# Attention steps of a macaron block: the turn of the row maxima becomes the last TensorE product of a step, and ScalarE's copies are reordered with it

## The chip, the cores and the metric

The kernel runs on one core of a Trainium2 chip. The metric is the device time of one execution in microseconds. TensorE (PE) does matrix products and turns (transposes), VectorE (DVE) and ScalarE (ACT) work elementwise and empty PSUM, GpSimd (POOL) works on SBUF and starts indirect DMAs, SyncE (SP) starts the other DMAs. Each engine works through its own instructions in order and waits on semaphores.

## The reference

The input is x of 8 batches x 512 tokens x 128 channels. The block is

```
x = x + 0.5 * moe(layernorm(x))
x = x + attention(layernorm(x))
x = x + 0.5 * moe(layernorm(x))
```

```python
# attention: 8 query heads, 4 key/value heads, head size 16
q, k, v = x @ Wq, x @ Wk, x @ Wv           # q and k rotated by position
scores = q k / 4 + head_scale * (q[:3].dir)(k[:3].dir)
allowed = (j <= i) & ((j < 4) | (j >= i - 127))   # window of 128 and 4 sinks
out = softmax(where(allowed, scores, -inf)) @ v
return out @ Wo
```

moe is a top-1 router over 16 experts with a capacity of 320 tokens each; an expert is gelu(tokens @ w1) @ w2 with 512 hidden units.

## The kernel before, in words

The program has five stages one after the other: routing of all batches, the 16 experts, attention with the second routing woven into it, the 16 experts again, and the writing out. The change touches attention alone, from about 160 to 470 us of the profile.

Attention works on tiles of 128 tokens: 8 batches (b = 0 to 7) of 4 tiles, 32 tiles in all. Every engine runs `step(b)` for b from -3 to 7, written out in full, and in it four steps t = 0 to 3. A step has the number k = 4b + t and works at several tiles at once, by distance:

- d = k + 2: `turn_q`, `turn_k` turn the stacked queries and keys, ScalarE copies them to qT and kT (L1016, L1037)
- c = k + 1: `scores` (L711) and `sink_scores` (L723, not for a batch's first tile) give the scores with queries on the partitions; VectorE's `maxima` (L1267 to L1290) takes the row maxima, splits their negatives into three bf16 parts (nm3, semaphore nm_split) and subtracts at the sinks (psd, ps_diff); `turn_max` (L747) turns nm3 into bank 6, and ScalarE copies it into qT's last 12 rows (L1051, nm_copied), then takes the sinks' exponentials (L1057)
- k: `turned_scores` (L737, L740) in two halves, keys on the partitions, with the maxima subtracted through those 12 rows; ScalarE's exponentials write probs (L1024, L1027)
- e = k - 1: `turn_sinks` (L753), ScalarE's `sinks_copy` (L997), `values` in two halves (L772; the second with the sinks, L780); the next step's `sums_copy` (L991) reads them
- f = k - 2: `turn_sums` (L788), VectorE's `output` (L1333, L1336: tile `on`, semaphore o_normed), `turn_out` (L794), ScalarE's `out_copy` (L1003, tile oT), `project` (L799), VectorE's `add` (L1328) into x

PSUM has eight banks. sc[0] and sc[1] take two each and hold the scores and the turned scores. Bank 4 holds the turns of q, k, out and the router; bank 5 the values; bank 6 in turn `turn_sinks`, `turn_sums`, `turn_max`, and `a_turn` or `a_project`; bank 7 the sink scores, `sink_values` (L759, at t = 1), the router's logits and ranks, and `project`. A `Bank` remembers its last user, and `take` makes the next one wait for the engine that reads that one out:

```python
bank6.take(pe, b, nm_copied, lambda b: b * TB + d + 1)
```

The next batches' projection is spread over the steps. At t = 1 VectorE takes the means of batch b + 3 (L1125) and GpSimd the reciprocal deviation (`rstds`, L1437), behind its copy of a tile of v (vaug, L1492) that waits for `values`; at t = 2 VectorE makes the shift (anbias, L1135), and ScalarE normalises batch b + 3 (an, L897); at t = 3 `a_turn` (L676) turns it, and ScalarE copies it (anT, L1066); at t = 0 and 1 `a_project` (L683) makes half of q, k and v of batch b + 2, which `qkv_copy` (L983, L984) copies out and GpSimd's `rope` rotates (L435 to L438). VectorE bends (L1297 to L1303, t = 3) and stacks them (L1312 to L1322, t = 0 and 1).

The second routing of batch b - 1 begins at t = 3: nbias (L1135), ScalarE's xn in two pairs of tiles (L897; the second pair behind `out_copy`), `r_turn` (L550) in bank 4, `r_copy` (L909, xnT); the logits (`r_logit`, L558) follow in the next iteration, at t = 0 (batch b - 2 there), and the ranks (`r_ranks`, L566, L568) at t = 2.

The order within a step is written out by hand, for each engine in its own function. `closing()` drains the last tiles.

Of the kernel before, what the change touches and what calls it, by code (L numbers as in the profile page):

```python
# [150 lines left out]
def macaron(nc, x, Wq, Wk, Wv, Wo, head_scales, head_dirs, gate_w, w1, w2, out):  # L151
# [17 lines left out]
    with ctx:  # L169
# [216 lines left out]
        def has(i, n):  # L386

            return not isinstance(i, int) or 0 <= i < n
# [142 lines left out]
        def _(pe):  # L531
# [269 lines left out]
            def step(b):  # L801
                for t in range(TB):
                    k = b * TB + t
                    c, d, e, f = k + 1, k + 2, k - 1, k - 2
                    tc, td, te = (t + 1) % TB, (t + 2) % TB, (t - 1) % TB
                    be, bd = b + (t - 1) // TB, b + (t + 2) // TB
                    if t == 1 and has(b, B):
                        sink_values(b)
                    if has(c, TILES):
                        scores(c, tc)  # L810
                        if tc:
                            sink_scores(tc, b)
                    if has(e, TILES) and te:
                        turn_sinks(te, be, b)
                    if has(d, TILES):
                        turn_q(d, td, bd, b, t + 2)
                    if has(f, TILES):
                        turn_sums(f, b, t - 2)
                    if has(k, TILES):
                        turned_scores(k, t, 0, has(c, TILES))  # L820
                    if has(e, TILES):
                        values(e, te, 0, be)
                    if has(d, TILES):
                        turn_k(d, td, b, t + 2)
                    if has(k, TILES):
                        turned_scores(k, t, 1, has(c, TILES))
                    if t == 0 and has(b - 2, B):
                        r_logit(b - 2 + B, b, lambda i: i - 2 + B, bank7, b7)
                    if t == 2 and has(b - 2, B):
                        r_ranks(b - 2 + B, b, lambda i: i - 2 + B, bank7, b7)  # L830
                    if has(c, TILES):
                        turn_max(c, b, t + 1)
                    if has(f, TILES):
                        turn_out(f, b, t - 2)
                    if has(e, TILES):
                        values(e, te, 1, be)
                    if t == 3 and has(b - 1, B):
                        r_turn(b - 1 + B, b, lambda i: i - 1 + B, bank4, b4, (b - 1 + B) * TB)
                    if has(f, TILES):
                        project(f, b, t - 2)  # L840
                    if t < 2 and has(b + 2, B):
                        a_project(b + 2, b, t)
                        if t == 1 and isinstance(b, int) and b == -2:

                            warm(5)
                    if t == 3 and has(b + 3, B):
                        a_turn(b + 3, b)
                        if isinstance(b, int) and b < -1:

                            warm(2 if b == -3 else 5)  # L850

            def closing():

# [37 lines left out]
        def _(act):  # L891
# [113 lines left out]
            def step(b):  # L1005
                for t in range(TB):
# [11 lines left out]
                    for h in range(2):  # L1018
# [16 lines left out]
                        if h == 0 and has(d, TILES):  # L1035
                            act.wait_ge(k_turned, d + 1)
                            nc.scalar.copy(kT[0:KR, :, td, :], b4h[0:KR, 0:KV * P].rearrange("r (k q) -> r k q", k=KV)).then_inc(k_copied, 1)  # L1037
                    if has(f, TILES):
                        out_copy(f)
                    if t == 2 and has(b + 3, B):  # L1040
# [5 lines left out]
                            normalise((b + 3) * TB, an, arstd, anbias, a_xn)  # L1046
                    if t == 3 and has(b - 1, B):
                        normalise((b - 1) * TB, xn, rstd[0], nbias, r_xn, (2, 3))
                    if has(c, TILES):
                        act.wait_ge(nm_turned, c + 1)  # L1050
                        nc.scalar.copy(qT[KR:KR + MR, :, :, tc, :].rearrange("r k g q -> r g k q"),  # L1051
                                       b6h[KR:KR + MR, 0:G * P].rearrange("r (g q) -> r g q", g=G).unsqueeze(2).to_broadcast([MR, G, KV, P])).then_inc(nm_copied, 1)
                        if tc:
                            act.wait_ge(ps_diff, b * ST + tc)

                            wait(act, ps_turned, b * ST + tc - 2)
                            nc.scalar.activation(psk[tc % 2][:, :], psd[:].rearrange("p h s -> p (h s)"), ACT.Exp).then_inc(ps_exp, 1)  # L1057
                    if t < 2 and has(b + 2, B):
                        qkv_copy(b + 2, t)
                    if t == 3 and has(b - 1, B):  # L1060
                        r_copy(b - 1 + B)
                    if t == 3 and has(b + 3, B):
                        act.wait_ge(a_turned, b + 4)

                        wait(act, a_qkv, (b + 3) * 2)
                        nc.scalar.copy(anT[:].rearrange("p t c -> p (t c)"), b6[:, :]).then_inc(a_xnT, 1)  # L1066
                    if t == 0 and has(b - 2, B):

                        r_pay(b - 2)
# [484 lines left out]
```

## Time and profile before

| | us |
|---|---|
| median of 3 runs | 584.96 |
| lowest, highest | 583.82, 585.14 |
| the profiled execution | 581.86 |
| its span in the trace | 579.9 |
| busy: TensorE, VectorE, ScalarE, GpSimd | 474.1, 348.6, 315.7, 222.1 |

The profile is of one execution. Its times count from the start of its span. An idle time in square brackets stands before the row's instruction, with what ended it; "x8" is the number of instructions merged in a row. Matmuls overlap their neighbours, so the distance of two starts is what a product costs TensorE, and the second column is how long one lasts or all merged ones together.

### The profile page before, as it was taken

To read this page: it belongs to the slowest core of one execution; us is meant where nothing else is said; L and a number is where in the kernel's file an instruction comes from. 1 tells how busy PE (TensorE), PEld (TensorE's weight loads), DVE (VectorE), ACT (ScalarE), POOL (GpSimd) and SP (SyncE) were. 2 spreads that over 40 slices of the span, in tenths; PEclk is the share of its full clock that TensorE was granted. 3 is DMA by queue.
4 is the path that set the end of the run, shared out by engine and by line. 5 is a ranking of instruction groups with operands and counts; after the bars stand their busy time and mean duration, and the time that the engine had idled before them with its cause. 6 is when DMAs were issued, how large, how long until landed. Compare 5 with 4: busy or idle time off the path is not lost.

```text
span 579.9 us, 11050 instructions
## 1 busy us (share of the span) xinstructions
PE 474.1 (82%) x3092; PEld 314.7 (54%) x3092; DVE 348.6 (60%) x1848; ACT 315.7 (54%) x627; POOL 222.1 (38%) x267
## 2 busy tenths in 40 slices
PE   4445499999274889999899998989899965999991
PEld 3334277777133555566565555656565543777770
DVE  5756223433148778969979799788966563243420
ACT  5345054444134486686777867777686641444440
POOL 2767304545635050410615317152120451054555
PEclk9999999999786699989999999999999986999996
DMA  8911245554236000000000000000000111455540
GB/s 299 329 52 49 72 132 159 181 163 151 78 108 226 0 2 1 20 1 2 19 6 24 16 6 29 6 25 16 28 7 11 41 45 55 134 159 174 158 129 30
DMA packets 44697, 45.59 MB, mean 79 GB/s; under 512 B 4919, under 2 KB 34000, under 8 KB 44616
## 3 DMA queue, kind: packets, MB, share of 16 engines
q1 hardware_dynamic: 40040, 36.79, 20.8%
q0 software_dynamic: 4608, 8.22, 4.1%
q8 instruction: 22, 0.36, 0.3%
q14 instruction: 27, 0.22, 0.1%
HBM read 29.27 MB, written 19.17 MB: 84 GB/s over the span
## 4 chain that ended last, share of the span: by engine, by line
PE 47%; DVE 29%; issue 8%; ACT 6%; DMA 4%; POOL 4%; SPq 1%; POOLq 0%; DVEq 0%; ACTq 0%
PE sc L603 12%; PE b L613 12%; DVE junk L1267 11%; PE b L772 3%; PE sc L711 3%; DMA slots<-pay,slot_i 2%; POOL slots L1447 2%; PE b L683 2%; PE b L592 2%; PE b L627 2%; ACT qT L1051 2%; PE sc L539 1%; ACT xn L897 1%; PE b L780 1%; DVE nrest L1284 1%
## 5 line engine op out<-in xcount | busy, mean ns | idle before, releaser
L1267 DVE CUSTOM_DVE_ANT_0 junk<-sc,cht 128x256 bf16<-128x256 f32 (+1 forms) x256 | 82.2, 386 | 9.2 <-PE sc L711 7.6
L1447 POOL DMA_INDIRECT slots<-pay,slot_i x64 | 63.6, 994 | 37.0 <-issue 20.4
L948 ACT ACTIVATE hT<-sc 128x320 f32<-128x320 f32 x128 | 56.0, 438 | 37.0 <-PE sc L603 26.1
L1492 POOL COPY vaug<-vall 128x64 f32<-128x64 f32 x32 | 8.4, 265 | 176.5 <-PE b L780 113.4
L603 PE MATMUL sc<-enT,w1s 128*128 128x320 f32 x256 | 74.0, 433 | 0.6 <-DVE enT L1230 0.4
L613 PE MATMUL b<-hT,w2s 128*128 128x320 f32 x256 | 73.8, 432 | 0.0
L772 PE MATMUL b<-probs,vaug 128*32 128x256 f32 x448 | 59.8, 386 | 0.0
L1467 POOL DMA_INDIRECT out<-yrow,ytok x40 | 38.9, 973 | 54.3 <-DVE yrow L1240 44.6
L1467 POOL DMA_INDIRECT x<-yrow,ytok x40 | 38.9, 973 | 54.1 <-DVE yrow L1240 44.4
L1024 ACT ACTIVATE probs<-sc 128x1024 f32<-128x1024 f32 x48 | 49.1, 1023 | 17.9 <-PE sc L740 17.9
L603 PEld LDWEIGHTS sc<-enT,w1s 128*128 128x128 f32 x256 | 47.5, 190 | 19.6 <-issue 1.5
L613 PEld LDWEIGHTS b<-hT,w2s 128*128 128x128 f32 x256 | 47.4, 190 | 17.7
L1222 DVE TENSOR_SCALAR en<-rows 128x128 f32<-128x128 f32 (+1 forms) x80 | 22.3, 363 | 55.4 <-DMA rows<-slots 55.3
L955 ACT COPY yT<-b 128x320 f32<-128x320 f32 x32 | 13.6, 426 | 71.8 <-PE b L613 37.4
L737 PE MATMUL sc<-cht 128*128 128x512 bf16 (+1 forms) x128 | 45.0, 358 | 3.0 <-DVE mx L1267 2.2
L1240 DVE SCALAR_TENSOR_TENSOR yrow<-b,rows 128x128 f32<-128x128 f32 x80 | 22.2, 345 | 39.1 <-PE b L627 39.1
L740 PE MATMUL sc<-qT,kT 108*128 108x256 bf16 x224 | 45.0, 274 | 0.0
L1016 ACT COPY qT<-b 96x1024 bf16<-96x1024 bf16 x32 | 32.2, 1007 | 18.7 <-PE b L691 18.7
L539 PE MATMUL sc<-cht 128*128 128x512 bf16 x42 | 15.7, 527 | 28.4 <-DMA slots<-pay,slot_i 16.4
L897 ACT ACTIVATE xn<-xall,nbias,rstd 128x128 f32<-128x128 f32 x64 | 27.2, 485 | 18.8 <-DVE nbias L1135 18.8
L1051 ACT COPY qT<-b 12x1024 bf16<-12x1024 bf16 x32 | 32.2, 1005 | 1.7 <-PE b L747 1.0
L711 PE MATMUL sc<-kT,qT 96*128 96x256 bf16 (+1 forms) x256 | 32.5, 274 | 0.7 <-ACT kT L1037 0.7
(162 smaller groups left out, 943.5 us busy)
## 6 DMA issues: line engine op xcount, KB each, us to landing
w1s<-in_L_ffn_w SPq DMA_DIRECT2D x32, 256.0 KB, 3.1
w2s<-in_L_ffn_w SPq DMA_DIRECT2D x32, 256.0 KB, 2.7
slots<-fresh SPq DMA_DIRECT2D x16, 330.0 KB, 4.7
rows<-slots SPq DMA_DIRECT2D x16, 330.0 KB, 3.4
xall<-in_L_attn_x SPq DMA_DIRECT2D x8, 256.0 KB, 3.9
xall<-x SPq DMA_DIRECT2D x8, 256.0 KB, 2.6
out<-xall SPq DMA_DIRECT2D x8, 256.0 KB, 2.2
slots<-pay,slot_i POOLq DMA_INDIRECT x64
```

The lines of the kernel that those rows point to most:

```text
L603: mm(hid[f], w1s[a][:, P * f:P * (f + 1)], enT[:, :, HALF * a:HALF * (a + 1)], start=True, stop=True).then_inc(e_hid, 1)
L613: last = mm(yps[a], w2s[a][:, f, :], hT[a][:, f, :], start=(f == 0), stop=(f == FC - 1))
L711: last = mm(bank[:, g, lo:2 * P], qT[0:KR, j, g, t, :], kT[0:KR, j, t - 1:t + 1, :] if t else kT[0:KR, j, t, :], start=(g == 0), stop=(g = ...
L737: mm(bank[:, lo:], identb, tab16["turned_window"].rearrange("p (b q) -> p b q", b=2)[:, lo:].unsqueeze(2).to_broadcast([P, 2 - lo, G, P]), ...
L740: last = mm(bank[:, kb], kT[:, j, t - 1 + kb, :], qT[:, j, :, t, :], start=False, stop=(kb == 1), skip_group_check=True)
L772: last = mm(b5[2 * HD * j:2 * HD * (j + 1), 0:G * P], vaug[:, t - 1 + kb, j, :], probs[t % 2][:, j, kb].rearrange("p g q -> p (g q)"), sta ...
L948: nc.scalar.activation(hT[a][:, f, :], hid[f], ACT.Gelu_apprx_tanh).then_inc(e_gelu, 1)
L1024: nc.scalar.activation(probs[t % 2][:, 2 * h:2 * h + 2].rearrange("p j b g q -> p j (b g q)"), sc[h][:], ACT.Exp).then_inc(st_exp, 1)
L1051: nc.scalar.copy(qT[KR:KR + MR, :, :, tc, :].rearrange("r k g q -> r g k q"), b6h[KR:KR + MR, 0:G * P].rearrange("r (g q) -> r g q", g=G). ...
L1267: ins = v.tensor_tensor_reduce(junk[:, H // 2 * h + i, lo:], sc[h][:, i // G, 2 * P * (i % G) + lo:2 * P * (i % G + 1)], tab16["window"][: ...
L1447: gp.indirect_dma_start(out=slots_d[phase], out_offset=bass.IndirectOffsetOnAxis(ap=slot_i[s][:, t:t + 1], axis=0), in_=pay[s][:, t, :], i ...
L1467: gp.indirect_dma_start(out=to, out_offset=bass.IndirectOffsetOnAxis(ap=ytok[u][:, c:c + 1], axis=0), in_=yrow[u][:, c, :], in_offset=None ...
```

## The change

On TensorE `turn_max` moves from the front of a step's last part to its very end. `a_turn` and `a_project` move to the front of that part, then come the second half of `values`, `turn_out`, `r_turn` and `project`; `values` is now ahead of `turn_out`. On ScalarE the copies of anT and of q, k and v move from the end of the step to the place ahead of `out_copy`, and `r_copy` to the place behind the router's second pair of normalisations, ahead of the copy of the maxima. VectorE, GpSimd and SyncE keep their order. No instruction is added or taken out; the waits of the banks follow the new order.

```diff
--- before.py
+++ after.py
@@ -828,26 +828,26 @@
                         r_logit(b - 2 + B, b, lambda i: i - 2 + B, bank7, b7)
                     if t == 2 and has(b - 2, B):
                         r_ranks(b - 2 + B, b, lambda i: i - 2 + B, bank7, b7)
-                    if has(c, TILES):
-                        turn_max(c, b, t + 1)
+                    if t == 3 and has(b + 3, B):
+                        a_turn(b + 3, b)
+                        if isinstance(b, int) and b < -1:
+
+                            warm(2 if b == -3 else 5)
+                    if t < 2 and has(b + 2, B):
+                        a_project(b + 2, b, t)
+                        if t == 1 and isinstance(b, int) and b == -2:
+
+                            warm(5)
+                    if has(e, TILES):
+                        values(e, te, 1, be)
                     if has(f, TILES):
                         turn_out(f, b, t - 2)
-                    if has(e, TILES):
-                        values(e, te, 1, be)
                     if t == 3 and has(b - 1, B):
                         r_turn(b - 1 + B, b, lambda i: i - 1 + B, bank4, b4, (b - 1 + B) * TB)
                     if has(f, TILES):
                         project(f, b, t - 2)
-                    if t < 2 and has(b + 2, B):
-                        a_project(b + 2, b, t)
-                        if t == 1 and isinstance(b, int) and b == -2:
-
-                            warm(5)
-                    if t == 3 and has(b + 3, B):
-                        a_turn(b + 3, b)
-                        if isinstance(b, int) and b < -1:
-
-                            warm(2 if b == -3 else 5)
+                    if has(c, TILES):
+                        turn_max(c, b, t + 1)
 
             def closing():
 
@@ -1035,6 +1035,13 @@
                         if h == 0 and has(d, TILES):
                             act.wait_ge(k_turned, d + 1)
                             nc.scalar.copy(kT[0:KR, :, td, :], b4h[0:KR, 0:KV * P].rearrange("r (k q) -> r k q", k=KV)).then_inc(k_copied, 1)
+                    if t == 3 and has(b + 3, B):
+                        act.wait_ge(a_turned, b + 4)
+
+                        wait(act, a_qkv, (b + 3) * 2)
+                        nc.scalar.copy(anT[:].rearrange("p t c -> p (t c)"), b6[:, :]).then_inc(a_xnT, 1)
+                    if t < 2 and has(b + 2, B):
+                        qkv_copy(b + 2, t)
                     if has(f, TILES):
                         out_copy(f)
                     if t == 2 and has(b + 3, B):
@@ -1046,6 +1053,7 @@
                             normalise((b + 3) * TB, an, arstd, anbias, a_xn)
                     if t == 3 and has(b - 1, B):
                         normalise((b - 1) * TB, xn, rstd[0], nbias, r_xn, (2, 3))
+                        r_copy(b - 1 + B)
                     if has(c, TILES):
                         act.wait_ge(nm_turned, c + 1)
                         nc.scalar.copy(qT[KR:KR + MR, :, :, tc, :].rearrange("r k g q -> r g k q"),
@@ -1055,15 +1063,6 @@
 
                             wait(act, ps_turned, b * ST + tc - 2)
                             nc.scalar.activation(psk[tc % 2][:, :], psd[:].rearrange("p h s -> p (h s)"), ACT.Exp).then_inc(ps_exp, 1)
-                    if t < 2 and has(b + 2, B):
-                        qkv_copy(b + 2, t)
-                    if t == 3 and has(b - 1, B):
-                        r_copy(b - 1 + B)
-                    if t == 3 and has(b + 3, B):
-                        act.wait_ge(a_turned, b + 4)
-
-                        wait(act, a_qkv, (b + 3) * 2)
-                        nc.scalar.copy(anT[:].rearrange("p t c -> p (t c)"), b6[:, :]).then_inc(a_xnT, 1)
                     if t == 0 and has(b - 2, B):
 
                         r_pay(b - 2)
```

## Rows read from the trace of the kernel before

**Rows 1.** Busy time by stage, one middle iteration; columns: stretch, length, busy us (instructions), granted clock, DMA share, GB/s

```profile
297.70:333.40 35.70, 32.84 (x280) 20.91 (x281) 31.14 (x172) 26.85 (x51) 13.49 (x18) 1.00 0.05 16
```

**Rows 2.** Timeline of TensorE, 312 to 350 us; columns: start, us, line, operation, idle before

```profile
312.88 1.10 PE L683 MATMUL b<-wqkv,anT 128*128 128x256 f32 x4 [0.63 <-ACT qT L1051]
...
313.82 1.04 PE L711 MATMUL sc<-kT,qT 96*128 96x256 bf16 x8
...
320.04 0.19 PE L566 MATMUL b<-onehot,cht 128*128 128x64 bf16 x1 [0.72 <-DVE psd L1290]
...
320.49 0.27 PE L747 MATMUL b<-cht,nm 128*12 128x128 bf16 x2 [0.16 <-DVE on L1336]
...
320.69 0.33 PE L794 MATMUL b<-cft,on 128*128 128x128 f32 x1
...
320.95 1.06 PE L772 MATMUL b<-probs,vaug 128*32 128x256 f32 x8
...
322.57 0.49 PE L799 MATMUL b<-wo,oT 128*128 128x128 f32 x2
...
322.90 0.61 PE L711 MATMUL sc<-kT,qT 96*128 96x128 bf16 x8
...
323.34 0.27 PE L753 MATMUL b<-cft,psk 128*32 128x128 f32 x1
...
331.54 1.04 PE L711 MATMUL sc<-kT,qT 96*128 96x256 bf16 x8
...
336.42 1.04 PE L558 MATMUL b<-gwT,xnT 128*128 128x16 f32 x8 [0.24 <-DVE psd L1290]
...
341.09 1.05 PE L711 MATMUL sc<-kT,qT 96*128 96x256 bf16 x8
```

**Rows 3.** Timeline of ScalarE, 312 to 350 us

```profile
311.73 1.01 ACT L1051 COPY qT<-b 12x1024 bf16<-12x1024 bf16 x1
...
321.05 0.27 ACT L1003 COPY oT<-b 128x128 f32<-128x128 f32 x1 [0.67 <-PE b L794]
...
322.12 1.00 ACT L1051 COPY qT<-b 12x1024 bf16<-12x1024 bf16 x1
...
323.40 0.37 ACT L991 COPY ou<-b 128x256 f32<-128x256 f32 x1
...
329.07 0.89 ACT L897 ACTIVATE xn<-xall,nbias,rstd 128x128 f32<-128x128 f32 x2
```

**Rows 4.** Timeline of VectorE, 312 to 350 us

```profile
313.73 0.76 DVE L1135 SCALAR_TENSOR_TENSOR anbias<-amv,arstd 128x4 f32<-128x4 f32 x1
...
331.03 0.29 DVE L1328 TENSOR_TENSOR xall<-b,xall 128x128 f32<-128x128 f32 x1 [1.51 <-PE b L799]
...
332.17 0.42 DVE L1267 CUSTOM_DVE_ANT_0 junk<-sc,cht 128x256 bf16<-128x256 f32 x1 [0.85 <-PE sc L711]
```

**Rows 5.** Timeline of GpSimd, 298 to 350 us

```profile
311.97 0.44 POOL L1492 COPY vaug<-vall 128x64 f32<-128x64 f32 x1 [6.16 <-PE b L772]
```

**Rows 6.** Timeline of TensorE, first iterations, 158 to 262 us

```profile
195.90 2.05 PE L683 MATMUL b<-wqkv,anT 128*128 128x256 f32 x4 [1.23 <-ACT qT L1051]
...
206.87 1.10 PE L683 MATMUL b<-wqkv,anT 128*128 128x256 f32 x4 [1.60 <-ACT qT L1051]
...
248.09 0.27 PE L747 MATMUL b<-cht,nm 128*12 128x128 bf16 x2 [1.15 <-DVE on L1336]
```

**Rows 7.** Busy time by stage, two short stretches of the first iterations; columns as in rows 1

```profile
204.00:208.00 4.00, 2.40 (x17) 1.40 (x16) 3.49 (x18) 2.64 (x4) 2.59 (x4) 1.00 0.00 0
...
250.00:252.00 2.00, 2.00 (x16) 1.81 (x15) 0.85 (x6) 1.33 (x3) 1.21 (x2) 0.55 0.00 0
```

**Rows 8.** Timeline of TensorE, last iterations, 400 to 484 us

```profile
425.55 0.61 PE L711 MATMUL sc<-kT,qT 96*128 96x128 bf16 x8
...
433.60 0.60 PE L711 MATMUL sc<-kT,qT 96*128 96x256 bf16 x4
...
470.72 0.49 PE L799 MATMUL b<-wo,oT 128*128 128x128 f32 x2 [0.35 <-ACT oT L1003]
```

## Prediction, made before the change was run

> **What bounds the kernel now.** I read four views: the busy time by stage, the timelines of TensorE, ScalarE, VectorE and GpSimd over one whole iteration of the attention loop, the chain of waits, and the timelines of the first and last iterations. In a middle iteration TensorE is busy 32.84 of 35.70 us and VectorE 31.14 [rows 1]; neither alone sets the pace. The iteration's four steps begin with their scores at 313.82 (t=2), 322.90 (t=3), 331.54 (t=0) and 341.09 (t=1) and it repeats every 35.68 us [rows 2]: the steps last 9.08, 8.64, 9.55 and 8.41 us. The chain of waits runs on VectorE from the maxima of t=1 (341.7) through t=2 to the shift of t=3, then over ScalarE's normalisation and TensorE into the scores of t=0, then VectorE again until TensorE's router logits (336.42), then TensorE until 341. So t=1 and t=2 are VectorE's, t=3 and t=0 end on TensorE: VectorE waits 1.51 us for the projection and 0.85 us for the scores [rows 4], while TensorE stands for little more than the 0.24 us ahead of the logits [rows 2]. TensorE work that moves inside t=1 and t=2 buys nothing; any new wait in t=3 or t=0 is paid in full.
>
> **What the edit does to each engine.** No instruction is added or removed and no DMA moves; the order changes on two in-order engines. turn_max still costs 0.20 us of TensorE (320.49 to 320.69), turn_out 0.26, values and the sink products 1.62 (320.95 to 322.57), project 0.33 [rows 2]. What changes is what stands between a product and the copy that its successor waits for.
>
> *(a) Bank 6.* turn_max is followed in the same bank by turn_sinks and turn_sums of the next step. ScalarE's copy of the maxima takes 1.00 us (322.12) [rows 3]. Before, 2.4 us of products stood between turn_max and turn_sinks, plus the scores. Now only the scores do: 0.44 us at t=3 (322.90 to 323.34), about 1.08 with the sink scores elsewhere. turn_max ends 0.07 us after the scores may start; 0.03 us later the copy starts, 1.00 us later it ends, and TensorE follows 0.14 us behind (the copy of 311.73 ends at 312.74, its reader starts at 312.88 [rows 2, 3]); 0.03 us, the time in which ScalarE follows TensorE (turn_out ends at 321.02, oT's copy starts at 321.05), is the lower bound. So turn_sinks stands at 1.14 to 1.25 us after the scores' start: a stall of 0.8 us at t=3 and 0.1 to 0.2 at t=0 and t=2. Behind it ScalarE's queue holds the sink exponentials and the sums copy (323.40 is 1.28 us after the maxima's copy began [rows 3]), then the sink copy; turn_sums waits for that, and the turned scores begin 2.3 us after the scores instead of 1.50 at t=3, 2.45 instead of 2.25 at t=0. If the scores did cover the copy, this term would be nothing.
>
> *(b) turn_out now stands right ahead of project.* The copy between them was hidden by values. TensorE waited 0.35 us for it where nothing stood between [rows 8]; with the 0.07 us by which the turn outlasts its slot that is 0.42 us at each of t=0 and t=2. At t=1 VectorE hides it.
>
> *(c) t=3: ScalarE's queue.* out_copy comes after anT's copy and waits for turn_out, which is now behind the 1.62 us of values; the second pair of normalisations (0.89 us, 329.07 [rows 3]) is behind out_copy, and r_turn needs them. Before, they ran under values. Counting from t=3's scores at 0: turned scores begin 2.3 (a) and end, with values' first half and turn_k between their halves (3.1 us as before), 5.4 to 5.5, a_turn 6.0, values 7.6, turn_out ends 7.95, out_copy 8.24, second normalised tile 9.03, r_turn 9.27, project 9.5, turn_max 9.7. Step t=3 goes from 8.64 to 9.7: +1.07 us, in which (a) is contained. Its bounds: 0.8, if every handover takes 0.03 instead of 0.14 us, and 1.3, if the normalisations start 0.2 us later than I place them.
>
> *(d) t=0.* The logits (336.42) still start when VectorE's sink difference is done, 4.88 us after the scores [rows 2], so (a) costs nothing there. Then a_project 0.95, values 1.62, turn_out 0.26, (b) 0.42, project, turn_max; the next sink_values waits for VectorE's addition after project (about 0.3 us after turn_max; earlier it was long done). Together +0.74 us. a_project does not gain: it now waits for `on` (o_normed) in bank 6, which turn_max waited for before.
>
> *(e) t=1.* a_project no longer waits 0.63 us for the maxima's copy (312.88 [rows 2]); VectorE hides this in full. But values come later: a_project starts when turn_max did (310.74 in the frame of [rows 2]) and takes 0.94 us, the first-tile values 0.56 and 0.07 of overhang, so they end at 312.31, not 311.83, and GpSimd's vaug copy (311.97 [rows 5]) waits for them, its rstd behind it, VectorE's anbias (313.73 [rows 4]) behind that. VectorE's maxima start up to 0.45 us later. I take 0.4, near the upper row, since GpSimd is a plain queue; the lower bound is 0. The anbias row lasts 0.76 us for four elements a partition, beside the rope's first product on GpSimd. The Trainium skill (SBUF — State Buffer, Who interferes with whom) has a VectorE instruction with two SBUF inputs block on a GpSimd one that reads; by that it would stay at 0.76 behind the rope's first product and the shift be 0.44, without it the shift could shrink to nothing.
>
> *(f) t=2.* Values run behind the ranks, whose wait of 0.72 us for the sink difference (320.04 [rows 2]) stays. (b) costs 0.42, of which 0.16 us replaces the wait at 320.49: the scores of t=3 start 0.28 us later.
>
> Iterations b=2, 3, 4: 0.74 (t=0) + 0.4 (t=1) + 0.28 (t=2) + 1.07 (t=3) = 2.5 us each, 7.5. b=5 has no shift to wait for and no a_turn, and TensorE's t=1 saves 0.28 (0.63 less (b)): 2.0. In b=6 t=3 is shorter, 8.05 us [rows 8], and TensorE bounds them: t=1 +0.2, t=2 +0.7 ((a) 0.25 and (b) 0.42), t=3 +1.2, together 2.1. b=7: 0.2 + 0.2 + 0.7, and in its last step no scores cover the copy: 1.2 us for it, 0.3 for the sink copy, 0.8 for the router turn, 2.3; together 3.4.
>
> **What is gained.** In the first iterations a_project stood behind turn_max: waits of 1.23 and 1.60 us for the maxima's copy [rows 6]. Both vanish; turn_max waits for the qkv copies instead, which are short. I take 2.6 of the 2.83 (bounds 0 and 2.83). b=0: t=2 fills a wait for `on`, 0.3, t=3 loses 1.35: -1.55. b=1: t=0 +0.76; t=2 fills the wait of 1.15 us at 248.09 [rows 6], net -0.7 with (b) and (e); t=3 +1.07, less 0.77 if the low clock after that wait does not come back [rows 7]: +0.36. Together -1.2 us.
>
> **Sum.** -1.2 + 7.5 + 2.0 + 2.1 + 3.4 = +13.8 us. On the profiled execution (581.86, span 579.9) that is 595.7; it lies 3.10 under the median of the runs, 584.96, so I forecast 584.96 + 13.8 = 598.8. The expert phases before and behind attention are untouched.
>
> **Rivals.**
> 1. *The clock falls too.* In 250 to 252 the granted clock was 0.55, that is, nearly all at 1.2 GHz, some 2 us after TensorE had stood for 1.15 [rows 6, 7]; the half clock there costs 0.9 us. The new order puts 0.42 and 0.8 us of standing within 2.5 us around t=3's scores, and 0.9 us at r_turn. Against it: 1.60 us of standing before 206.87 did not lower it (1.00 from 204 to 208 [rows 7]), and in [rows 1] it is 1.00. One drop in each of nine or ten steps gives 8 to 10 us: 607.
> 2. *The stalls are half hidden.* If ScalarE and TensorE shift against each other so that the sink turn's stall reaches no later product, (a) and the shift (e) go: some 1.2 us less in each of seven iterations, 598.8 - 8.4 = 590.
> 3. *Faster.* The edit fills TensorE's waits for the maxima: 0.16 and 0.25 for `on` and 0.63 for the copy per iteration, 1.04 in five of them, 5.2, plus 3.8 in the first two: 584.96 - 9.0 = 576. It decides if the maxima's copy (1.0 us) fits under the scores in every step, and the router's normalisations don't hang on out_copy. For it: TensorE is the busiest engine. Against it: at t=3 the scores are 0.44 us, and t=1 and t=2 are VectorE's. The Trainium skill (Perfetto Trace Analysis, Identifying the Most-Contended Engine) says to improve the busiest engine first, with a caveat on TensorE's busy time; read so, this rival would lead.
> 4. *No change*, if the gains of the first iterations (up to 2.83 + 1.15 us) meet losses of the same size because nothing but (b) costs: 585.
>
> **Chances.** Forecast 0.60 (own range 593 to 604: the early gain from 0 to 2.83, (e) from 0 to 0.45 in three iterations, 0.03 to 0.14 in each of some 30 handovers); rival 1 0.16; rival 2 0.09; rival 3 0.11; rival 4 0.04. Two executions can differ by 0.2%, about what a measurement of this kernel tells from no change. Faster 0.12, within 0.2% 0.04, slower 0.84. From 588 to 609 leaves out rivals 3 and 4 and the far end of rival 1: 0.19.
>
> **What would show it.** The trace after: turn_sinks at t=3 with some 0.8 us of idle before it, put down to ScalarE's copy of qT; project behind a wait of 0.35 to 0.42 us for oT; r_turn waiting for ScalarE's xn; in the middle iterations a period of 38.2 us; VectorE's wait for project at t=3 about 1 us longer; a_project in the first two iterations with no wait for the copy. I am wrong if the period is 35.7 or less, if turn_sinks doesn't wait, or if the granted clock in the middle falls under 1.00.

## The result, and the profile after

The changed kernel takes 609.26 us (median of 10 runs, 604.54 to 612.34), the kernel before 584.75 us (10 runs, 581.73 to 585.48). The ratio is 1.0423, 95% interval 1.0391 to 1.0455: 24.5 us slower where 13.8 were forecast, and just past the upper end of the range (609). One more execution of the changed kernel, 615.89 us at a mean granted clock of 0.911 where the others had 0.919 to 0.938, counts as slow and is left out.

First the page of the changed kernel: span, busy time, the granted clock in 40 slices, and the chain by engine.

```profile
span 604.9 us, 11050 instructions
...
PE 492.5 (81%) x3092; PEld 321.3 (53%) x3092; DVE 352.9 (58%) x1848; ACT 315.9 (52%) x627; POOL 221.2 (37%) x267
...
PEclk9999999999595998999999998899887886999996
...
PE 59%; DVE 17%; issue 7%; ACT 7%; DMA 4%; POOL 4%; SPq 1%; POOLq 0%; ACTq 0%; DVEq 0%
```

The number of instructions is the same. TensorE's busy time rose by 18.4 us, from 474.1, though no product was added. The chain moved to TensorE (59%, before 47%; VectorE 17%, before 29%). From the 25th to the 32nd slice the clock's digits hold six 8s and 7s where before they held 9.

One middle iteration on TensorE (start, us, line, operation, idle before and its releaser; its four steps begin at 317.06, 326.91, 336.62 and 346.96):

```profile
326.28 0.49 PE L799 MATMUL b<-wo,oT 128*128 128x128 f32 x2 [0.35 <-ACT oT L1003]
326.70 0.28 PE L747 MATMUL b<-cht,nm 128*12 128x128 bf16 x2
326.91 0.62 PE L711 MATMUL sc<-kT,qT 96*128 96x128 bf16 x8
328.18 0.27 PE L753 MATMUL b<-cft,psk 128*32 128x128 f32 x1 [0.65 <-ACT qT L1059]
...
335.15 1.10 PE L550 MATMUL b<-cft,xn 128*128 128x128 f32 x4 [0.35 <-ACT oT L1003]
...
336.62 1.05 PE L711 MATMUL sc<-kT,qT 96*128 96x256 bf16 x8
...
338.05 0.27 PE L753 MATMUL b<-cft,psk 128*32 128x128 f32 x1 [0.17 <-ACT qT L1059]
...
341.52 1.04 PE L558 MATMUL b<-gwT,xnT 128*128 128x16 f32 x8
342.40 1.11 PE L683 MATMUL b<-wqkv,anT 128*128 128x256 f32 x4
...
345.75 0.49 PE L799 MATMUL b<-wo,oT 128*128 128x128 f32 x2 [0.35 <-ACT oT L1003]
...
346.62 0.40 PE L759 MATMUL b<-vaug,cft 4*32 4x128 f32 x2 [0.18 <-DVE xall L1327]
346.96 1.05 PE L711 MATMUL sc<-kT,qT 96*128 96x256 bf16 x8
...
366.30 0.36 PE L753 MATMUL b<-cft,psk 128*32 128x128 f32 x1 [0.65 <-ACT qT L1059]
367.73 0.64 PE L737 MATMUL sc<-cht 128*128 128x512 bf16 x1
```

The waits of the prediction are there, with two differences: 0.65 us for the maxima's copy ahead of turn_sinks at t=3 (328.18), 0.17 at t=0 (338.05), but none at t=2; 0.35 for oT ahead of project at t=2 and t=0; and r_turn at 335.15 stands first behind the same copy of oT, which frees bank 4 for it, and only then, inside its 1.10 us, behind the second pair of normalisations. a_project (342.40) has lost its wait, and the logits (341.52) still start 4.90 us after the scores of t=0, 4.88 before. The iteration takes 38.13 us (308.83 to 346.96), before 35.68 (from 313.82 [rows 2] to 349.50, the next t=2, below); 38.2 were forecast. The last line is something else: its 0.64 us is 0.38 for the same product elsewhere, so here TensorE ran at the lower of its two clocks.

```profile
349.50 0.71 PE L711 MATMUL sc<-kT,qT 96*128 96x256 bf16 x5
```

ScalarE and VectorE around t=3 and t=2:

```profile
327.03 1.00 ACT L1059 COPY qT<-b 12x1024 bf16<-12x1024 bf16 x1
...
334.83 0.27 ACT L1003 COPY oT<-b 128x128 f32<-128x128 f32 x1 [0.82 <-PE b L794]
335.00 0.88 ACT L897 ACTIVATE xn<-xall,nbias,rstd 128x128 f32<-128x128 f32 x2
```

```profile
336.52 0.29 DVE L1327 TENSOR_TENSOR xall<-b,xall 128x128 f32<-128x128 f32 x1 [2.98 <-PE b L799]
337.27 0.42 DVE L1266 CUSTOM_DVE_ANT_0 junk<-sc,cht 128x256 bf16<-128x256 f32 x1 [0.46 <-PE sc L711]
...
355.38 0.96 DVE L1134 SCALAR_TENSOR_TENSOR anbias<-amv,arstd 128x4 f32<-128x4 f32 x1
356.27 0.41 DVE L1266 CUSTOM_DVE_ANT_0 junk<-sc,cht 128x256 bf16<-128x256 f32 x1
```

The maxima's copy ends at 328.03, and turn_sinks follows at 328.18. oT's copy waits 0.82 us for turn_out, and the second pair of normalisations stands behind it, as step (c) had it; VectorE waits 2.98 us for the projection where it waited 1.51 [rows 4], 1.47 longer where about 1 was forecast. The shift anbias ends at 356.34 and the maxima start 1.08 us after their scores, 0.44 later than before: the upper value of (e).

The waits of TensorE from 262 to 460 us of the changed kernel (line, releaser: us in total, times, longest):

```profile
PE b L799 <- ACT oT L1003: 5.8, 16, 0.5
PE b L753 <- ACT qT L1059: 4.2, 11, 0.6
PE b L566 <- DVE psd L1289: 2.9, 4, 0.8
PE b L550 <- ACT oT L1003: 1.8, 5, 0.4
```

The new waits (first, second and fourth line) are 11.8 us in 32 places, none over 0.7 us. They do not all come on top: with the smaller groups the listed waits of this stretch are 17.6 us in 50 places, and in the kernel before they are 14.1 us in 38 places; three kinds of those, 6.7 us, are gone now (2.5 for the maxima's copy, 2.2 for `on` ahead of turn_max, 2.0 for kT). And the busy time by stage of the changed kernel (stretch, length, busy us and instructions of PE, PEld, DVE, ACT and POOL, granted clock, DMA share, GB/s):

```profile
262.00:300.00 38.00, 33.90 (x280) 21.05 (x279) 31.45 (x172) 26.81 (x51) 10.13 (x15) 1.00 0.03 11
300.00:340.00 40.00, 35.85 (x299) 22.45 (x300) 33.45 (x182) 28.47 (x54) 13.25 (x18) 1.00 0.05 15
340.00:380.00 40.00, 35.91 (x286) 22.05 (x282) 32.06 (x176) 27.25 (x51) 13.24 (x18) 0.96 0.05 15
380.00:420.00 40.00, 36.61 (x297) 23.46 (x297) 31.47 (x171) 26.08 (x47) 12.22 (x17) 0.96 0.05 15
420.00:460.00 40.00, 36.76 (x285) 22.45 (x281) 26.21 (x162) 24.32 (x43) 7.20 (x11) 0.90 0.05 14
...
364.00:368.00 4.00, 3.00 (x25) 2.37 (x25) 3.55 (x28) 3.25 (x8) 2.19 (x3) 0.79 0.05 17
368.00:372.00 4.00, 4.00 (x27) 2.11 (x26) 3.39 (x12) 2.84 (x6) 0.00 (x0) 0.78 0.01 2
...
460.00:464.00 4.00, 4.00 (x29) 2.83 (x29) 2.94 (x16) 2.62 (x6) 0.00 (x0) 0.50 0.07 23
```

Before, the clock was 1.00 from 262 to 460. Now it is 1.00 up to 340, and then 0.96, 0.96 and 0.90. In stretches of 4 us it is under 0.90 from 364 to 372, 384 to 392, 424 to 428, 440 to 448 and 456 to 468: around the scores of t=3 (365.03, 439.86) or t=1 (386.41, 423.22, 460.40), that is, behind the waits of t=2 or t=0. Once it is low, TensorE is busy without a break (368 to 372, 460 to 464). What about these waits lowers the clock the trace doesn't say: 14.1 us of short waits in the kernel before left it at 1.00.

Where the scores of t=0 start, iteration by iteration, gives the account. The cost of an iteration is what the difference to the kernel before grows by; the last column is the experiment "fill" (below), the same order with idle-filling products. Profiled executions, us:

```
iteration      forecast   changed kernel   fill
up to b=0                     -0.7         -1.3
b=0             -1.55         -0.4         +1.4
b=1             +0.36         +1.3         +0.4
b=2, 3       2.5, 2.5      2.4, 2.4     2.4, 2.4
b=4               2.5          3.8          2.4
b=5               2.0          3.4          2.8
b=6               2.1          4.6          2.1
b=7 and end       3.4          8.1          5.8
sum              13.8         25.0         18.5
```

b=2 and b=3, which had no low clock, cost what was forecast. From b=4 to b=6 each costs 1.3 to 2.5 us more. The sums are those of single executions (581.86 before, 607.12, and 600.23 in fill, its slowest of four); in the medians they are 24.5 and 14.9. From the scores of t=0 of b=2 to the last scores of attention the changed kernel takes 208.74 us (260.44 to 469.18) and fill 201.99 (260.70 to 462.69): 6.75 us in this pair of executions.

### The profile page after: what moved, and what is told of

It reads as the page before. It is cut to its first block, busy times and chain, and to the rows that moved or that the text cites. A ratio compares the mean times of both kernels' runs of the same rounds, so it can differ in the third digit from the quotient of the medians.

```text
span 604.9 us, 11050 instructions
## 1 busy us (share of the span) xinstructions
PE 492.5 (81%) x3092; PEld 321.3 (53%) x3092; DVE 352.9 (58%) x1848; ACT 315.9 (52%) x627; POOL 221.2 (37%) x267
## 4 chain that ended last, share of the span: by engine, by line
PE 59%; DVE 17%; issue 7%; ACT 7%; DMA 4%; POOL 4%; SPq 1%; POOLq 0%; ACTq 0%; DVEq 0%
PE sc L603 12%; PE b L613 11%; PE b L772 7%; DVE junk L1266 5%; PE sc L737 4%; PE sc L740 3%; PE b L780 2%; ACT qT L1059 2%; DMA slots<-pay,slot_i 2%; PE b L691 2%; PE sc L711 2%; PE b L683 2%; POOL slots L1446 2%; PE b L592 2%; PE b L627 2%
## 5 line engine op out<-in xcount | busy, mean ns | idle before, releaser
L772 PE MATMUL b<-probs,vaug 128*32 128x256 f32 x448 | 61.3, 394 | 0.0
L613 PEld LDWEIGHTS b<-hT,w2s 128*128 128x128 f32 x256 | 47.5, 190 | 17.6
L737 PE MATMUL sc<-cht 128*128 128x512 bf16 (+1 forms) x128 | 48.6, 385 | 3.6 <-DVE mx L1266 3.6
L740 PE MATMUL sc<-qT,kT 108*128 108x256 bf16 x224 | 48.9, 293 | 0.0
L1016 ACT COPY qT<-b 96x1024 bf16<-96x1024 bf16 x32 | 32.2, 1007 | 13.4 <-PE b L691 11.8
L1327 DVE TENSOR_TENSOR xall<-b,xall 128x128 f32<-128x128 f32 x32 | 9.3, 290 | 48.2 <-PE b L799 48.2
```

Of the source, the lines that this page charges most:

```text
L613: last = mm(yps[a], w2s[a][:, f, :], hT[a][:, f, :], start=(f == 0), stop=(f == FC - 1))
L737: mm(bank[:, lo:], identb, tab16["turned_window"].rearrange("p (b q) -> p b q", b=2)[:, lo:].unsqueeze(2).to_broadcast([P, 2 - lo, G, P]), ...
L740: last = mm(bank[:, kb], kT[:, j, t - 1 + kb, :], qT[:, j, :, t, :], start=False, stop=(kb == 1), skip_group_check=True)
L772: last = mm(b5[2 * HD * j:2 * HD * (j + 1), 0:G * P], vaug[:, t - 1 + kb, j, :], probs[t % 2][:, j, kb].rearrange("p g q -> p (g q)"), sta ...
L1016: nc.scalar.copy(qT[0:KR, :, :, td, :].rearrange("r k g q -> r (k g) q"), b4h[0:KR, :].rearrange("r (h q) -> r h q", h=H)).then_inc(q_copi ...
```

## The experiments

The theory (A): the order costs the forecast's stalls, some 14 us, and the other 10 or 11 are the granted clock, which the many short waits bring down. The rival (B): those 10 us are waits too (ScalarE's queue, bank 6) and would stay at full clock.

**fill**: the changed kernel with products of no use (of 128x512, into banks that are free then) in the waits: two ahead of turn_sinks at t=3, four in the last step, one behind each turn_out.

```diff
+                    if t == 3 and has(e, TILES):
+                        fill(bank4, b4, 2 if has(c, TILES) else 4)
                     if has(e, TILES) and te:
                         turn_sinks(te, be, b)
...
                         turn_out(f, b, t - 2)
+                        fill(bank7, b7, 1)
```

> The changed kernel, with TensorE products of no use (512 columns, into banks 4 and 7) in its new waits: two (0.43 us) in the 0.65 us ahead of the sink turn at t=3, four in the last step, one (0.22 us) in each 0.35 us wait between turn_out and the product behind it. The output is not touched. Theory A (the order's own stalls cost about 14 us, and falls of TensorE's granted clock from the new waits the other 10): the granted clock stays at 1.00 from 300 to 480 us and the time is 597 to 601. Theory B (the stalls alone cost all 24, the lower clock hangs on nothing in the waits): no change, 607 to 611. Theory C (the products get in the way): above 612.

598.25 us (596.9 to 600.23), before 583.35; ratio 1.0241 (1.0190 to 1.0292). Its TensorE around t=3, and its stretches:

```profile
326.02 0.38 PE L539 MATMUL b<-cht 128*128 128x512 bf16 x1
326.54 0.49 PE L804 MATMUL b<-wo,oT 128*128 128x128 f32 x2
...
327.17 0.62 PE L711 MATMUL sc<-kT,qT 96*128 96x128 bf16 x8
327.62 0.60 PE L539 MATMUL b<-cht 128*128 128x512 bf16 x2
328.43 0.27 PE L753 MATMUL b<-cft,psk 128*32 128x128 f32 x1 [0.21 <-ACT qT L1068]
```

```profile
340.00:380.00 40.00, 37.02 (x302) 22.22 (x299) 33.23 (x184) 28.11 (x54) 13.28 (x18) 1.00 0.05 15
380.00:420.00 40.00, 37.56 (x303) 22.80 (x303) 32.04 (x176) 25.52 (x47) 12.42 (x18) 1.00 0.05 15
420.00:460.00 40.00, 37.92 (x322) 22.90 (x323) 28.48 (x173) 28.06 (x50) 7.13 (x11) 1.00 0.05 17
```

The handovers keep their length: turn_sinks starts 1.26 us after the scores, 1.27 in the changed kernel, and the iteration takes 38.12 us against 38.13. The clock is 1.00 from 262 to 480, as theory A had it, and 11.0 us of the median are gone. (By the ratios it is 10.6.) A holds and B falls: adding work to the order that was slower made it faster, and in the middle iterations the clock is all that it changed.

The end of attention in fill (the sink turn of 479.69 and two stretches behind it), and the same place in the kernel before (463.55, 468 to 472):

```profile
479.69 0.27 PE L753 MATMUL b<-cft,psk 128*32 128x128 f32 x1
...
480.00:484.00 4.00, 3.67 (x27) 2.13 (x28) 3.09 (x19) 2.21 (x7) 0.72 (x1) 0.64 0.00 0
484.00:488.00 4.00, 3.99 (x20) 3.14 (x20) 2.04 (x13) 1.01 (x4) 0.48 (x1) 0.50 0.00 0
```

```profile
463.55 0.27 PE L753 MATMUL b<-cft,psk 128*32 128x128 f32 x1
...
468.00:472.00 4.00, 2.95 (x20) 1.97 (x21) 3.24 (x21) 1.34 (x6) 2.01 (x2) 1.00 0.05 15
```

From the scores of t=0 of b=7 to this sink turn, the last, fill takes 33.35 us at full clock (446.34 to 479.69) and the kernel before 29.95 (433.60 to 463.55): 3.4 us, just what was forecast for b=7. The other 2.4 us of fill's 5.8 come behind it, where fill runs at half clock before attention has ended and the kernel before does not. They don't belong to the order: the changed kernel, with the same order, takes 115.8 us from this point to its end, fill 118.7, the kernel before 116.3.

**fill_sink** and **fill_out** have only the first or only the second of fill's two insertions.

> The kernel fill with the products of no use only ahead of the sink turn at t=3 (two of 512 columns, four in the last step). Theory A (the granted clock falls because of the new waits, and each filled wait makes falls rarer): between the changed kernel and fill, 600 to 606. If the clock hangs on this wait alone: 597 to 599. If it hangs on the waits for oT alone: 607 to 610.

> The kernel fill with the products of no use only between turn_out and what waits for oT behind it (one of 512 columns each). Theory A: 600 to 606. If the clock hangs on these waits alone: 597 to 599. If it hangs on the wait ahead of the sink turn alone: 607 to 610.

601.79 us (598.57 to 603.11), ratio 1.0317 (1.0275 to 1.0358), and 602.68 (600.08 to 604.4), ratio 1.0334 (1.0288 to 1.0381). By the ratios either brings back about half of what fill does. So neither kind of wait is the cause by itself: filling either kind makes the falls rarer. The profiled execution of each, the fastest of its four, has 1.00 in all five stretches from 262 to 460 us; the others have lower mean clocks, 0.937 to 0.939 in fill_sink and 0.941 to 0.948 in fill_out.

**out_first**: the changed kernel with turn_out back in front of values, so that values cover oT's copy and out_copy no longer waits.

```diff
-                        values(e, te, 1, be)
-                    if has(f, TILES):
                         turn_out(f, b, t - 2)
+                    if has(e, TILES):
+                        values(e, te, 1, be)
```

> The changed kernel with turn_out put back ahead of values on TensorE; turn_max stays last. Theory A: the wait for oT at t=0 and t=2 goes (0.42 and 0.25 us), and at t=3 the normalisations run under values (about 1.0 us): 1.7 us less per iteration, with fewer falls of the clock 592 to 598. Rival (bank 6, that is turn_max right ahead of the sink turn, is the main cost): no more than 3 us gained, 605 to 608.

589.69 us (587.75 to 591.36), ratio 1.0112 (1.0062 to 1.0161). The iteration falls to 36.47 us (295.26 to 331.73), 1.66 less; 1.7 was forecast. The time is 2 us under the range that was expected. So of the 24.5 us, with the other moves in place, the place of turn_out carries 18: 1.66 in each of some seven iterations are 11.6. The rest goes with the clock, which is 1.00 in four of the five stretches from 262 to 460 us and 0.96 in the fourth (380 to 420); and **out_first_fill** (the same with fill's products ahead of turn_sinks) finds hardly anything left to bring back.

> The kernel out_first (589.7) with two products of no use ahead of the sink turn at t=3, four in the last step. Theory A: its period of 36.5 us stays, since the wait is there anyway, and only what is left of low clock goes: 587 to 590. Rival (the products cost TensorE their 0.43 us in each iteration): 592 to 594.

589.04 us (587.93 to 593.1), ratio 1.0110 (1.0055 to 1.0165).

Then the three moves, each made alone in the kernel before.

**max_last_alone**: turn_max to the end of the step, its copy to the end of ScalarE's.

```diff
-                    if has(c, TILES):
-                        turn_max(c, b, t + 1)
...
                         a_turn(b + 3, b)
+                    if has(c, TILES):
+                        turn_max(c, b, t + 1)
```

> The kernel before with turn_max alone put last, behind project, a_project and a_turn; ScalarE's copy of the maxima last too. turn_out stays ahead of values. Theory A: the sink turn waits at t=3, and turn_max at t=0 for the copies of q, k, v, 0.9 us; at t=1 VectorE hides it: about 1.2 us per iteration, 589 to 594. Rival (bank 6 is the main cost): 600 or more.

598.29 us (597.21 to 599.26), ratio 1.0248 (1.0198 to 1.0297). Its middle iteration costs 2.45 us more than before, where 1.2 was expected: t=3 alone takes 1.27 us more, as turn_max waits 0.77 us there for anT's copy, which was not reckoned with. This kernel also speaks for theory A. Its middle iteration is as long as the changed kernel's (38.13 us) and it is 11 us faster, with a clock of 0.99 where the changed kernel has 0.96:

```profile
262.00:460.00 198.00, 175.41 (x1494) 111.63 (x1492) 156.27 (x882) 137.01 (x253) 57.37 (x79) 0.99 0.05 14
```

Yet its TensorE waits more, 21.4 us in 48 places from 262 to 460, the longest 0.8 us. Neither the number nor the sum of the short waits settles whether the clock falls.

**values_first_alone**: values in front of turn_out, ScalarE unchanged.

```diff
-                        turn_out(f, b, t - 2)
-                    if has(e, TILES):
                         values(e, te, 1, be)
+                    if has(f, TILES):
+                        turn_out(f, b, t - 2)
```

> The kernel before with values alone put ahead of turn_out; turn_max stays in front of both. Theory A: out_copy is bare at t=0 and t=2 (0.42, 0.25 us) and ScalarE's second normalisations come late at t=3 (0.6 to 0.9 us): 1.5 us per iteration, 592 to 598. Rival (these copies are hidden elsewhere): 585 to 588.

616.26 us (612.54 to 617.63), ratio 1.0565 (1.0515 to 1.0615). TensorE of this kernel:

```profile
325.99 1.10 PE L683 MATMUL b<-wqkv,anT 128*128 128x256 f32 x4 [0.63 <-ACT qT L1051]
...
335.62 0.49 PE L799 MATMUL b<-wo,oT 128*128 128x128 f32 x2 [0.35 <-ACT oT L1003]
...
337.51 0.27 PE L753 MATMUL b<-cft,psk 128*32 128x128 f32 x1 [0.96 <-ACT qT L1051]
...
347.36 0.66 PE L676 MATMUL b<-cft,an 128*128 128x128 f32 x4 [0.47 <-ACT qT L1051]
```

**proj_first_alone**: a_turn and a_project, with ScalarE's copies of their results, in front of turn_max.

```diff
+                    if t == 3 and has(b + 3, B):
+                        a_turn(b + 3, b)
+                    if t < 2 and has(b + 2, B):
+                        a_project(b + 2, b, t)
                     if has(c, TILES):
                         turn_max(c, b, t + 1)
```

> The kernel before with a_turn and a_project alone put in front of turn_max on TensorE, and ScalarE's copies of anT and of q, k, v in front of out_copy. Theory A: the first iterations gain 2.6 us, but turn_max now waits in bank 6 for those copies, 0.85 us at t=0 and 1.3 to 1.5 us at t=3, where all of TensorE's last part is behind it: 2.2 us per iteration, 592 to 598. Rival (the projection's wait for the maxima's copy, 0.63 us at t=1 and 0.05 at t=3, is what the edit is worth in every iteration): 579 to 582.

613.12 us (608.72 to 614.74), ratio 1.0489 (1.0453 to 1.0524). TensorE of this kernel:

```profile
347.27 0.27 PE L747 MATMUL b<-cht,nm 128*12 128x128 bf16 x2 [1.55 <-ACT anT L1042]
...
358.78 0.27 PE L747 MATMUL b<-cht,nm 128*12 128x128 bf16 x2 [0.83 <-ACT vall L984]
```

I expected 589 to 594 of the first and 592 to 598 of the other two, and all three came out above, the last two by over 15 us. The costs don't add: a middle iteration costs 38.13 us with turn_max last (301.26 to 339.39 from t=0 to t=0), 41.11 with values first (306.74 to 347.85), 40.13 with the projection first (350.62 to 390.75), and 38.13 with all three. The second has a granted clock of 0.92 in it and the third 0.97, so part of their length is clock; but in b=5, where both ran at 1.00, values first costs 2.4 us (36.69, before 34.30) and the projection first 3.0 (37.25), and all three together 2.8 (37.11 in fill). The rows say why. With values first alone, ScalarE's in-order queue holds the maxima's copy behind out_copy, which now waits for turn_out; so bank 6 is free later, and turn_sinks waits 0.96 us at t=3 and a_turn 0.47 (the 0.63 us ahead of a_project is the one of before [rows 2]). With the projection first alone, turn_max follows it in bank 6 with nothing between, and waits 1.55 us for anT and 0.83 for the qkv copies. In the full change values stand between these two, and the rows show no such waits ahead of turn_max.

**norm_first**: the changed kernel with the second normalisations of t=3 in front of out_copy on ScalarE.

```diff
+                    if t == 3 and has(b - 1, B):
+                        normalise((b - 1) * TB, xn, rstd[0], nbias, r_xn, (2, 3))
                     if has(f, TILES):
                         out_copy(f)
...
-                        normalise((b - 1) * TB, xn, rstd[0], nbias, r_xn, (2, 3))
                         r_copy(b - 1 + B)
```

> The changed kernel with ScalarE's second pair of router normalisations at t=3 put ahead of out_copy. Theory A (queue order behind out_copy costs time at t=3): the router turn takes 0.66 instead of 1.10 us, 0.45 us less in each of seven iterations, with fewer falls of the clock 603 to 607. Rival (the wait for oT, not the normalisations, is all of it): 608 to 611.

607.79 us (601.45 to 615.37), ratio 1.0431 (1.0375 to 1.0488). 603 to 607 were expected. The iteration falls by 0.47 us (299.62 to 337.28): r_turn lasts 0.66 us (336.26) instead of 1.10, but still waits 0.36 ahead of it for oT. The total is not told apart from the changed kernel's.

**max_between**: the changed kernel with turn_max between turn_out and what waits for oT.

```diff
                         turn_out(f, b, t - 2)
+                    if has(c, TILES):
+                        turn_max(c, b, t + 1)
...
                         project(f, b, t - 2)
-                    if has(c, TILES):
-                        turn_max(c, b, t + 1)
```

> The changed kernel with turn_max between turn_out and the product that waits for oT. Theory A: 0.20 of each wait of 0.35 us is filled, but ScalarE takes the maxima's copy no earlier at t=2 and t=3: 0.2 to 0.5 us per iteration, 603 to 608. Rival (the place of turn_max at the very end is the main cost): 598 or less.

600.67 us (595.27 to 601.53), ratio 1.0268 (1.0202 to 1.0335), 2 to 7 us better than expected. The iteration takes 37.8 us (339.31 to 377.11), 0.33 less, which is 2 us in six iterations. By the ratios the gain is 9. Its four executions ran at 0.929 to 0.938 of the clock, the changed kernel's eleven at 0.919 to 0.938; and its five stretches from 262 to 460 us have 0.96, 0.96, 1.00, 1.00 and 0.96, the changed kernel's 1.00, 1.00, 0.96, 0.96 and 0.90. That the rest is clock is likely, but it wasn't tested by itself.

**early** uses the order of out_first up to t=1 of b=0 (k under 2), and the order of before from there:

```diff
+                    if k < 2:
+                        if t < 2 and has(b + 2, B):
+                            a_project(b + 2, b, t)
...
+                        if has(c, TILES):
+                            turn_max(c, b, t + 1)
+                    else:
...
```

> The kernel before with the projection in front, turn_out, values, project and turn_max last only in the steps up to t=1 of the first attention iteration (k under 2); all later steps as before. Theory A: the waits of 1.23 and 1.60 us for the maxima's copy go and VectorE lets 2.6 to 3.2 us of them through: 580 to 582 where the kernel before runs 583.5. Rival (VectorE or GpSimd takes the gain back by b=0, t=2): 583 to 584.

582.84 us (12 runs, 580.39 to 584.44), before 585.13 (23 runs); ratio 0.9962 (0.9944 to 0.9980). 580 to 582 were expected, with 583.5 before. The waits of 1.23 and 1.60 us of [rows 6] were what the change could gain, and taken alone the gain is kept: early is 2.3 us faster than the kernel before. Its trace shows one more thing:

```profile
248.06 0.27 PE L747 MATMUL b<-cht,nm 128*12 128x128 bf16 x2 [1.15 <-DVE on L1388]
...
250.00:252.00 2.00, 2.00 (x24) 1.61 (x24) 1.33 (x12) 1.77 (x5) 1.21 (x2) 1.00 0.03 8
```

The wait of 1.15 us is the same and at the same place as before (248.09 [rows 6]), but the clock behind it is 1.00, not 0.55 [rows 7]. So one wait, of this length, does not settle the fall either.

**early_t2** adds this, and it changes nothing that can be told from early; 1 to 2.5 us less were expected:

```diff
+                    elif t == 2 and b < 2:
+                        if has(e, TILES):
+                            values(e, te, 1, be)
+                        if has(f, TILES):
+                            turn_out(f, b, t - 2)
+                        if has(c, TILES):
+                            turn_max(c, b, t + 1)
+                        if has(f, TILES):
+                            project(f, b, t - 2)
```

> The kernel of early, and in t=2 of the first two iterations the second half of values ahead of turn_out and turn_max, to fill the waits of 0.74 and 1.15 us for the normalised output; turn_max stands between turn_out and project. Theory A: 0.5 and 0.9 us more, and the clock does not fall at 250 us: 1 to 2.5 us under early. Rival (the later copy of the maxima stalls the sink turn at t=3 by as much): the same as early.

582.63 us (12 runs, 579.32 to 584.78), ratio 0.9956 (0.9932 to 0.9980).

## Why the prediction missed

The direction was right, and the steps of a middle iteration came out within 0.2 us of what (a) to (f) give, though not every wait in them did. The step that failed is the one that took the granted clock of the middle as unchanged in the sum: the clock falling was rival 1, with a chance of 0.16 and a price of 8 to 10 us. In its place the runs showed a clock of 0.95 from 262 to 470 us, and 11.0 us that came back when the new waits were filled. Point by point:

- **(a)** Measured: stalls of 0.65 and 0.17 us, turn_sinks 1.27 us after t=3's scores; predicted 0.8, 0.1 to 0.2, and 1.14 to 1.25. The place is right to 0.02 us, the idle time 0.15 short. At t=2, where 0.1 to 0.2 was predicted too, turn_sinks doesn't wait (318.31 in the changed kernel, 1.25 us after the scores).
- **(b)** Measured 0.35 us for oT at t=2 and t=0. Right.
- **(c)** t=3 takes 9.71 us (9.7 predicted). The length is right, the way there only in part: r_turn waits 0.35 us for bank 4, which the prediction didn't have, and then 0.45 for the normalisations, which norm_first confirms.
- **(d)** t=0 takes 10.34 us, predicted 9.55 + 0.74 = 10.29, with 0.18 us for VectorE's addition ahead of L759. Right.
- **(e)** 0.44 us for the shift, 0.4 taken. Right. The Trainium skill (SBUF — State Buffer, Who interferes with whom) was cited for it, and the trace agrees: the shift ends 0.02 us after GpSimd's rope product (355.34, 0.98 us long), and lasted 0.96 us.
- **(f)** t=2 takes 9.85 us, 9.08 + 0.28 + 0.4 = 9.76 predicted (0.42 less 0.16 is 0.26, not 0.28; nothing hangs on it). Right to 0.1 us. Against that t=1 takes 8.23, not 8.41.
- **What is gained** was sized too high: b=0 and b=1 cost 0.9 us, where 1.2 were to be gained; with the 0.7 saved ahead of b=0, some 1.5 us are missing. The steps in which a_project stood behind turn_max give 2.5 of the 2.6 us, but t=2 of b=0 loses 0.8 where I had it gain 0.3, and t=1 and t=2 of b=1 lose 0.1 instead of gaining 0.7. Filling a wait for `on` with other work bought nothing there.
- **b=5** was sized too low: 2.8 us in fill, 2.0 predicted. Its t=3 takes 1.34 us more than before (9.27, 7.93).
- **The end** (b=7 and what follows) was right at full clock: 3.4 us to the sink turn of 479.69 in fill. The 5.8 and 8.1 us of the table have low clock in them.
- **The clock.** The fills, which leave the handovers of the middle iterations as they are, return 11.0 us of the median. From 262 to 470 us the clock averages 0.95 where it was 1.00; 208 x 0.05 = 10.4 us is the most that this can cost, if all of it reached the end. In the pair of traces above 6.75 us do, and over eleven executions of the changed kernel the time falls by 4.4 us per 0.01 of mean clock (0.919 to 0.938), where 0.01 of 600 us is 6. Rival 1 priced one drop in each of nine or ten steps, 0.9 us each, and gave a total of 607. The total was near by luck: the stretches of 4 us show five falls, four that cost at most 1.7 us each and one at most 3.4 (for 364 to 372, 4 x (0.21 + 0.22)), not 0.9 us in every step. Its chance was too low, because it was judged by single long waits (1.60 us ahead of 206.87 had not lowered the clock [rows 6, 7]). The runs show that this is the wrong test: no new wait of the middle iterations exceeds 0.7 us, and the clock falls. What the right test is stays open (max_last_alone and early above).

What could have spoken for rival 1 is in the Trainium skill (TensorE: Matmul & The Clock Gate, A second HAM failure mode: psum-queue depth-cycling): in a kernel whose TensorE idles often for a moment between groups of products, as it cycles through PSUM banks, the clock swings between its two levels, and the throughput suffers. The trace agrees in kind: the copies out of bank 6 and out of turn_out's bank make such pieces, and the clock falls five times from 262 to 470 us. But the kernel before has such pieces as well, 14.1 us of them, and stayed at 1.00.

With the waits filled the order costs 14.9 us in the medians where 13.8 were forecast; the 10 to 11 us on top are the clock. That it is so near is in part luck: up to b=1 too much gain was forecast, and in fill's trace the iterations at full clock add up to some 16 us.

## What to carry to other kernels

Between a product and the product that needs its copied result keep work of other chains at least as long as the copy (here 0.35 us for a small copy, 1.0 for a long one); an order that reads as "put what is ready in front" can remove exactly this cover, and ScalarE's in-order copies pass the delay on. When a reordering adds short waits to a TensorE that is 90% busy, price the clock beside the waits, and don't judge it by their length or their sum: put idle-filling products into the waits as an experiment, and the difference is the clock. Where only the first iterations have the wait, change only those.

## What the hardware showed that was not expected

- The granted clock falls without any long wait: 11.8 us of new waits in 32 places, each 0.7 us or less, cost another 10 to 11 us in clock. The same order also ran whole iterations (b=2 and b=3) at 1.00.
- More short waits need not mean a lower clock. From 262 to 460 us the kernel before waited 14.1 us in 38 places at 1.00, the changed kernel 17.6 in 50 at 0.96, max_last_alone 21.4 in 48 at 0.99. And behind the same wait of 1.15 us the clock was 0.55 before and 1.00 in early. What decides is not shown.
- One or two products of no use in such waits (four in the last step) left the handovers where they were (38.12 us an iteration, 38.13 without) and returned 11.0 us.
- With out_first's 1.66 us less waiting in an iteration, the fills returned less than 1 us.
